# Graph layer with residual and layer norm: the output stage of one node tile moved into each pass of the edge loop

## The edit

The output stage of a node tile is done in every pass of the loop. A table made on the chip gives each pass the tile whose sums are complete; a tile that comes up again is computed and stored again, and the last store of it holds. Tiles 0 to 23 go through the loop, tile 24 (53 rows) is done behind it. ScalarE copies the tile's sums to a fixed place; TensorE multiplies them between its groups; ScalarE makes tanh of half the sum in place of the sigmoid (the output weights are halved) and copies the output out of PSUM; VectorE gates, adds the residual, takes the statistics, and finds the reciprocal root by an integer start and three Newton steps; ScalarE normalises, and SyncE loads and stores the tile's rows. The input x is now joined with the node factor in one array of rows. ScalarE's and SyncE's loops read the number of passes and the first tile of each pair.

```diff
+                def store_previous(it, done):
+                    tile = sp.snap(previous_reg, min_val=0, max_val=LIMIT - 1)
+                    sp.wait_ge(s_norm, it + 1)
+                    sp.dma_start(out_d[bass.ds(tile * P, P), :], normed[:, :]).then_inc(done, 16)
+
                 with sp.Fori(0, pairs) as v:
                     n = passes_of(sp, v)
+                    first = first_tile_of(sp, v)
                     with sp.Fori(0, n) as j:
                         it = sp.snap(reg, min_val=1, max_val=pairs * max_passes)
                         sp.reg_alu(next_pair, v + (j + 1) // n, pairs, ALU.min)
                         following = sp.snap(next_pair, min_val=0, max_val=pairs)
-                        for half in range(len(HALVES)):
-                            sp.wait_ge(s_hid_mm, it * 2 + (half + 1))
-                            load_edges(half, following)
+                        sp.wait_ge(s_hid_mm, it * 2 + 1)
+                        load_edges(0, following)
+                        tile = tile_of(sp, tile_reg, first, j)
+                        sp.wait_ge(s_fin, it)
+                        sp.dma_start(xa_t[:, :], xa_d[:, bass.ds(tile * P, P)]).then_inc(s_xa_rows, 16)
+                        sp.wait_ge(s_yv, it)
+                        sp.dma_start(rows_in[:, :], rows_d[bass.ds(tile * P, P), :]).then_inc(s_rows, 16)
+                        sp.wait_ge(s_hid_mm, it * 2 + 2)
+                        load_edges(1, following)
                         for q in range(len(INDEX_COLS)):
                             sp.wait_ge(s_prod, it * NG + 2 * (q + 1))
                             load_index(q, following)
+                        store_previous(it, s_out)
+                        sp.reg_mov(previous_reg, tile_reg)
                         sp.reg_add(reg, reg, 1)
...
+                store_previous(it, s_last_out)
+                sp.wait_ge(s_norm, it + 2)
+                sp.dma_start(out_d[full * P:n_nodes, :], last_gated[0:last_rows, :]).then_inc(s_last_out, 16)
+                sp.wait_ge(s_last_out, 32)
...
-            for b in range(len(NORM_SPLIT) - 1):
-                pool.wait_ge(s_rstd, b + 1)
-                for i in range(NORM_SPLIT[b], min(NORM_SPLIT[b + 1], NORM_DVE)):
-                    normalise(nc.gpsimd, i).then_inc(s_norm, 1)
...
+            def stage_sums(it, tile):
+
+                act.wait_ge(s_added, it * 2 + 4)
+                act.wait_ge(s_fin, it + 1)
+                for acc, sets, c in ((acc_k, COMP, 0), (acc_c, 2, COMP)):
+                    last = nc.scalar.activation(
+                        acc_t[:, c * P:(c + sets) * P].rearrange("p (s n) -> p s n", n=P),
+                        acc[:, :].rearrange("p (s n) -> p s n", n=NN)[:, :, bass.ds(tile * P, P)], ACT.Copy)
+                last.then_inc(s_staged, 1)
+
+            def gate_of(it):
+
+                act.wait_ge(s_fin, it + 2)
+                act.wait_ge(s_rows, it * 16 + 32)
+                act.wait_ge(s_yv, it + 1)
+                a = rows_in[:, FEAT:FEAT + 1]
+                nc.scalar.activation(gate_sb[:, :], out_ps[:, OUT_S:OUT_S + O_S], ACT.Tanh, scale=a)
+                nc.scalar.activation(out_sb[:, :], out_ps, ACT.Copy, scale=a).then_inc(s_gate, 1)
+
+            def normalise(it):
+                act.wait_ge(s_shift, it + 1)
+                act.wait_ge(s_out, it * 16 + 16)
+                nc.scalar.activation(normed[:, :], summed[:, :], ACT.Identity, bias=shift[:, :], scale=rstd[:, :])\
+                  .then_inc(s_norm, 1)
+
             act.wait_ge(s_ctl, 1)
-            n_it = act.value_load(passes_i[0:1, pairs:pairs + 1], min_val=pairs, max_val=pairs * max_passes)
-            with act.Fori(0, n_it) as it:
-                silu(it + 1, 0, False)
-                silu(it + 1, 1, False)
-                for u in (0, 1):
-
-                    act.wait_ge(s_agg, it * NG + (2 * NG - 1 + u))
-
-                    act.wait_ge(s_turned, it * 2 + (u + 1))
-                    nc.scalar.activation(sums_sb[:, u, :], sums_ps[u][:, 0:SUMS], ACT.Copy)\
-                      .then_inc(s_copied[u], 1)
-
-            for i in range(node_tiles):
-                rows = last_rows if i == node_tiles - 1 else P
-                act.wait_ge(s_fin, i + 1)
-                if i >= 2:
...
+            with act.register("scalar_iteration") as reg, act.register("scalar_tile") as tile_reg:
+                act.reg_mov(reg, 0)
+                with act.Fori(0, pairs) as v:
+                    n = passes_of(act, v)
+                    first = first_tile_of(act, v)
+                    with act.Fori(0, n) as j:
+                        it = counted(act, reg)
+                        silu(it + 1, 0, False)
+                        tile = tile_of(act, tile_reg, first, j)
+                        stage_sums(it, tile)
+                        silu(it + 1, 1, False)
+                        gate_of(it)
+                        for u in (0, 1):
+
+                            act.wait_ge(s_agg, it * NG + (2 * NG - 1 + u))
+
+                            act.wait_ge(s_turned, it * 2 + (u + 1))
+                            nc.scalar.activation(sums_sb[:, u, :], sums_ps[u][:, 0:SUMS], ACT.Copy)\
+                              .then_inc(s_copied[u], 1)
+                        normalise(it)
+                        act.reg_add(reg, reg, 1)
+                it = counted(act, reg)
+                act.wait_ge(s_fin, it + 2)
+                act.wait_ge(s_last_rows, 16)
+                nc.scalar.activation(last_gate[0:last_rows, :], last_out_ps[0:last_rows, OUT_S:OUT_S + O_S], ACT.Tanh,
+                                     scale=last_in[0:last_rows, FEAT:FEAT + 1]).then_inc(s_gate, 1)
+                normalise(it)
...
+            dve.wait_ge(s_const, 10)
+            low = unit_rows[:, 0:n_units].rearrange("p (v u) -> p v u", u=2)
+            link(nc.vector.tensor_tensor(reach[0][:, 0:pairs], low[:, :, 0], low[:, :, 1], ALU.min))
+            steps = [1 << k for k in range(6)]
+            assert sum(steps) >= pairs and steps[-1] <= PAD
+            for k, d in enumerate(steps):
+                a, b = reach[k % 2], reach[(k + 1) % 2]
+                link(nc.vector.tensor_tensor(b[:, 0:pairs], a[:, 0:pairs], a[:, d:d + pairs], ALU.min))
...
+            nc.vector.tensor_copy(first_tile_i[:, :], first_tile[:, :])
...
+            def gate_rows(it):
+
+                dve.wait_ge(s_gate, it + 1)
+                nc.vector.scalar_tensor_tensor(out=gated[:, 0:S_CH], in0=gate_sb[:, 0:S_CH], scalar=1.0,
+                                               in1=out_sb[:, OUT_S:OUT_S + S_CH], op0=ALU.add, op1=ALU.mult)
+                nc.vector.scalar_tensor_tensor(
+                    out=gated[:, S_CH:].rearrange("p (d k) -> p k d", k=3),
+                    in0=gate_sb[:, S_CH:].rearrange("p (k d) -> p k d", k=1).to_broadcast([P, 3, V_CH]), scalar=1.0,
+                    in1=out_sb[:, OUT_V[0]:O_ALL].rearrange("p (k d) -> p k d", k=3), op0=ALU.add, op1=ALU.mult)\
+                  .then_inc(s_gated, 1)
+                dve.wait_ge(s_gated, it + 1)
+                dve.wait_ge(s_rows, it * 16 + 16)
+                dve.wait_ge(s_norm, it + 1)
+                nc.vector.tensor_tensor(summed[:, :], gated[:, :], rows_in[:, 0:FEAT], ALU.add).then_inc(s_yv, 1)
+
+            def statistics(it):
+                dve.wait_ge(s_yv, it + 1)
+                nc.vector.bn_stats(bn[:, :], summed[:, :]).then_inc(s_stats, 1)
+
+            def aggregate():
+
+                nc.vector.bn_aggr(moments[:, :], bn[:, :]).then_inc(s_mom, 1)
+
+            def newton_step(k, r, moments):
+
+
+                half, root, t = half_var[0:r, :], rstd[0:r, :], newton[0:r, :]
+                if k == 0:
+                    return nc.vector.tensor_scalar(half, moments[0:r, 1:2], 1e-5, 0.5, ALU.add, ALU.mult)
+                if k == 1:
+                    return nc.vector.tensor_scalar(t.bitcast(I32), half.bitcast(I32), 1, None, ALU.logical_shift_right)
+                if k == 2:
+                    return nc.vector.tensor_scalar(root.bitcast(I32), t.bitcast(I32), -1.0, float(RSQRT_START),
+                                                   ALU.mult, ALU.add)
+                if k % 2 == 1:
+                    return nc.vector.scalar_tensor_tensor(out=t, in0=root, scalar=half, in1=root, op0=ALU.mult,
+                                                          op1=ALU.mult)
+                return nc.vector.scalar_tensor_tensor(out=root, in0=t, scalar=1.5, in1=root, op0=ALU.subtract,
+                                                      op1=ALU.mult)
+
+            def rsqrt(it, a, b):
+
+                for k in range(a, b):
+                    if k == 0:
+                        dve.wait_ge(s_mom, it + 1)
+                    else:
+                        dve.wait_ge(s_newton, it * NEWTON_OPS + k)
+                    newton_step(k, P, moments).then_inc(s_newton, 1)
+
+            def shift_of(it):
```

(133 more changed lines are left out.)

126 lines of the change are left out of this document (54 added, 72 removed).

## The computation

```python
h_s, h_v = s @ lin1_ws * a / 8, einsum(v, lin1_wv) * a / sqrt(32)      # a: one factor per node
w  = silu(edge_scalars @ fc_w1 / 8) @ fc_w2 / 8                         # 224 weights per edge
es, ev = h_s[edge_src], h_v[edge_src]                                   # gather of 160 floats per edge
m  = five products of w, es, ev and edge_attr
agg = segment_sum(m, edge_dst) / 4                                      # per destination node
pre_s = sc_s + agg_s @ lin2_ws * a / sqrt(96)
pre_v = sc_v + einsum(agg_v, lin2_wv) * a / sqrt(128)
gnn = concat(silu(pre_s[:, :64]), sigmoid(pre_s[:, 64:96]) * pre_v)
out = layernorm(x + gnn)                                                # over the 160 features
```

## Baseline

| what | value |
|---|---|
| time, median of 3 runs | 1116.48 us (1114.76 to 1117.0) |
| profiled execution: time, span | 1113.45 us, 1111.7 us |
| TensorE (PE) busy | 892.8 us, 80% |
| VectorE (DVE) busy | 731.7 us, 66% |
| ScalarE (ACT) busy | 140.6 us, 13% |
| GpSimd (POOL) busy | 801.7 us, 72% |
| chain that ended last | POOL 43%, issue 38%, DMA 6%, PE 4% |

### Its profile

The page is one execution under the profiler, slowest core; times in us unless marked ns, Lnnn a source line. Parts: engine busy times, 40 slices in busy tenths (PEclk is TensorE's granted clock), DMA queues, the critical chain, the costliest instruction groups (busy, mean ns, idle before and its releaser), DMA issues.

```text
span 1111.7 us, 32384 instructions
## 1 busy us (share of the span) xinstructions
PE 892.8 (80%) x10130; PEld 559.4 (50%) x10130; DVE 731.7 (66%) x1959; ACT 140.6 (13%) x314; POOL 801.7 (72%) x843
## 2 busy tenths in 40 slices
PE   8787788877878888887887778777887888778894
PEld 7354444544545444444554445444544554445594
DVE  5667666676666666666676666666666666666574
ACT  6110111101001110111011101110110111011122
POOL 5777777777777777777777777777777777777423
PEclk9889998999899998989989998998999889998997
DMA  8333334333343333334333333334334333333402
GB/s 248 84 84 99 97 86 103 83 101 85 98 101 85 101 84 100 96 87 101 85 101 84 99 100 83 100 83 100 87 98 102 83 101 84 99 99 85 113 8 72
DMA packets 109733, 105.31 MB, mean 95 GB/s; under 512 B 58002, under 2 KB 88252, under 8 KB 109724
## 3 DMA queue, kind: packets, MB, share of 16 engines
q0 software_dynamic: 38880, 66.14, 23.7%
q1 hardware_dynamic: 67164, 36.12, 12.6%
q10 hardware_dynamic: 3680, 2.94, 0.9%
HBM read 101.07 MB, written 4.05 MB: 95 GB/s over the span
## 4 chain that ended last, share of the span: by engine, by line
POOL 43%; issue 38%; DMA 6%; POOLq 4%; PE 4%; DVE 2%; DVEq 0%; ACT 0%; SPq 0%; ACTq 0%
POOL arena L384 42%; DMA arena<-h_table,index 5%; PE bank L845 3%; POOLq L248 2%; DVE arena L578 1%; POOL arena L269 1%; POOLq L377 1%; POOLq L392 1%; DMA index<-src_dram 0%; PE bank L735 0%; DMA acc_k<-xb_dram 0%; PE bank L737 0%; DVE arena L569 0%; POOLq L369 0%; POOLq L252 0%
## 5 line engine op out<-in xcount | busy, mean ns | idle before, releaser
L384 POOL DMA_INDIRECT arena<-h_table,index x812 | 772.5, 951 | 259.7 <-issue 240.4
L778 PE MATMUL bank<-arena,selector 128*32 128x160 f32 (+2 forms) x6496 | 380.5, 339 | 163.2 <-DVE arena L578 162.0
L778 PEld LDWEIGHTS bank<-arena,selector 128*32 128x32 f32 x6496 | 237.9, 112 | 259.0 <-DVE arena L578 224.9
L569 DVE TENSOR_TENSOR arena<-bank,arena 128x256 f32<-128x256 f32 x464 | 181.1, 390 | 258.7 <-DMA arena<-h_table,index 229.1
L578 DVE TENSOR_TENSOR arena<-bank,arena 128x288 f32<-128x288 f32 x812 | 334.5, 448 | 0.0
L758 PE MATMUL bank<-weights,hidden 64*128 64x224 f32 x1632 | 239.3, 410 | 0.0
L758 PEld LDWEIGHTS bank<-weights,hidden 64*128 64x128 f32 x1632 | 150.7, 204 | 132.4 <-issue 110.0
L748 PE MATMUL bank<-edges,weights 128*128 128x512 f32 x236 | 149.1, 719 | 37.8 <-DMA edges<-edges_dram 35.4
L440 ACT ACTIVATE hidden<-bank 128x512 f32<-128x512 f32 x118 | 64.2, 544 | 681.3 <-PE bank L748 681.3
L608 DVE TENSOR_TENSOR selector<-arena,attr 128x1024 f32<-128x1024 f32 x116 | 126.8, 1093 | 24.7 <-DVE arena L595 18.7
L595 DVE TENSOR_TENSOR arena<-iota,rel 128x256 f32<-128x256 f32 x116 | 44.9, 387 | 56.8 <-issue 56.8
(11 more groups left out here) (62 smaller groups left out, 210.8 us busy)
## 6 DMA issues: line engine op xcount, KB each, us to landing
edges<-edges_dram SPq DMA_DIRECT2D x59, 256.0 KB, 2.8
arena<-h_table,index POOLq DMA_INDIRECT x812, 2.7
edges<-edges_dram SPq DMA_DIRECT2D x59, 192.0 KB
index<-src_dram SPq DMA_DIRECT2D x177, 2.0 KB
attr<-attr_dram SPq DMA_DIRECT2D x60, 28.0 KB
arena<-x_dram SPq DMA_DIRECT2D x1, 1120.0 KB, 6.1
index<-src_dram SPq DMA_DIRECT2D x59, 1.0 KB
h_table<-arena ACTq DMA_DIRECT2D x1, 880.0 KB, 5.0
```

The costliest lines, as they stand in the source:

```text
L384: pool.indirect_dma_start(out=gathered[0:rows, j, :], out_offset=None, in_=table, in_offset=bass.IndirectOffsetOnAxis(ap=index[g // 2][0:r ...
L569: nc.vector.tensor_tensor(products[:, g, 0:n, AT_ES:].rearrange("p t (a c) -> p t a c", a=2)[:, :, :, 0:S_CH], wv[:, :, 0:2 * S_CH].rearra ...
L778: last = nc.tensor.matmul(sums_ps[ab][c * WINDOW:(c + 1) * WINDOW, to:to + count * length], selector[:, j * P + c * WINDOW:j * P + (c + 1) ...
```

## On the chip

The edit cost 31.1% of the run time.

The changed kernel takes 1461.89 us (median of 4 runs, 1461.46 to 1467.15) against 1116.74 us: 1.311 times the time before, 95% interval 1.309 to 1.314. The profiled execution has a span of 1465.3 us, the one before 1111.7.

What follows compares the result with a forecast made beforehand. A cycle through SyncE's two new waits was to bound the loop at 21.5 us a pass over GpSimd's 17.5: 58 x 4.0 = +232 us, minus 45, 1116 + 187, about 1300 us, range 1180 to 1400.

Steps and rivals of the forecast that it cites:

- the stretch on TensorE from the first hidden half to the end of the second turn: Term of the pass cycle on TensorE: first hidden half to the end of the second turn, 2.9 us.
- GpSimd's gathers, 17.5 us a pass: Inside the loop before: 14 gathers per pass, 0.951 us each and 0.30 us between them, set the pace over 58 passes.
- a cycle through SyncE's two new waits: SyncE's waits for normalisation before the store and for residual rows feed TensorE: 21.5 us a pass over GpSimd's 17.5, +232 us.
- the part behind the loop: Last group sum to the end: 62.6 us removed, one tile behind the loop needing about 14 us.
- the tables: Ahead of the loop: the tables cost about 3 us, leaving a net -45 us with the shorter tail.
- copies, normalisation, store and table read: Before the load of the edges' first half: about 2.7 us, added to 4.7 us from last sum group to hidden half.
- the output products: Term of the pass cycle on TensorE: output products, 30.2/25, 1.2 us.
- The stretch from the second hidden half to the last group sum: TensorE at the end of the pass cycle: 4.4 us, with the output products' 1.2 us a separate term.
- Sums, gating and the landing of the second half: Middle of the pass cycle: sums added and three gating steps 1.8 us; edges landing, with issues ahead, 3.2 us.
- hand-overs: Between the terms of the pass cycle: they raise the sum from 20.9 to 21.5 us.
- The strongest other case: In the loop, TensorE's slack swallows both waits, gathers keep 17.5 us, only the tail goes: about 1072 us; faster 0.10.

Runs made afterwards that it cites:

- the loads in order: Changed kernel with the store one pass later, the edges' second half right behind the first, residual rows behind the second index load: 1137.57 us, 1.024.

## Afterwards

### Why the prediction was right in direction and too small

The forecast was 1300 us and the kernel took 1461.9 us, 345 us more than before. (Below, a hidden half is TensorE's product of one half of the edges with the first layer's weights, a group sum its product with the selector, a turn its transposition of a unit's sums, and the residual rows are a tile's rows of x, which VectorE adds to the gated output.) The mechanism came out as forecast. What failed is the size of one term of the pass: the stretch on TensorE from the first hidden half to the end of the second turn was put at 2.9 us and took 5.05 us, because it was read from a pass in which TensorE had its full clock.

The main cause of the 345 us: the loop's next edges are loaded by SyncE, which works in program order, and the change put waits for the output stage in front of those loads, at the end of a pass (the store of the normalised rows, which waits for a normalisation that ScalarE does behind its copies of the last group sum) and before the second half of the edges (the residual rows). TensorE's in-order stream then stands still for them, so that TensorE, ScalarE, SyncE, the DMA, TensorE and VectorE take turns where they had overlapped: 24.3 us a pass against the gathers' 17.5. The loads themselves were no slower: 256 KB of edges landed 2.7 us behind their issue, 2.8 before. With the store alone moved one pass later the kernel took 1157.1 us in place of 1461.9; with the second half of the edges alone moved ahead, 1301.0; with both, and the residual rows behind the second index load, 1137.6; and with the first half loaded a pass ahead as well, 1085.7 us, 2.4% less than the 1111.9 us of the kernel before (this last edit holds only where every pair takes one pass, as here). The savings overlap (305 us, 161 us, and 324 us with both and the residual rows moved), which fits waits that lie on one cycle. That last kernel does all of the added work, so the work is not what cost the time.

Point by point:

- That GpSimd's gathers, 17.5 us a pass, set the loop before, and that a cycle through SyncE's two new waits would take their place: right. Idle GpSimd time in front of gathers rose from 259.7 to 642.1 us.
- That the part behind the loop shrinks from 62.6 to about 14 us: right in size, 63.8 to 14.1. The 62.6 was counted from a load that waits for the last group sum and was issued 1.2 us after its end.
- That the tables cost 3 us ahead of the loop: wrong. VectorE made them while the h table was still being stored, and the first gather starts at 25.0 us, 25.4 before; it waited for the h table in both.
- That copies, normalisation, store and table read put 2.7 us in front of the first half of the edges, 7.4 us from the last group sum to the hidden half: right, 7.5.
- That the stretch from the first hidden half to the end of the second turn takes 2.9 us: this is the term that failed most, 5.05 us measured. In the changed kernel TensorE's granted clock was 0.50 there, behind 5.0 us of idleness, and two products of 512 columns took 2.07 us, not 1.12. The profile of the kernel before had it already: in the pass right ahead of the one that was read, the same stretch took 5.04 us at 0.50, behind idle stretches of no more than 1.5 us, and over all passes the two products took 1.62 us on average (95.3 us over 59 pairs), not 1.12. One pass was taken for the rule. With TensorE's wait for the first half filled with products that nobody reads, it stayed at 1.00 there and the kernel took 1395.8 us, 66 less, although the clock then fell behind the second wait. The Trainium skill, TensorE: Matmul & The Clock Gate, section on the HAM clock gate, says that the throttled state is the default and that activity releases it, with the two levels 1.2 and 2.4 GHz; the trace agrees, with 0.50 behind the idle time and 1.00 later in the same pass.
- That the output products take 1.2 us: mis-read. The page's line of 30.2 us held only the products from one of the accumulators and left out those from x and from the other. The stretch from the second hidden half to the last group sum, 4.4 + 1.2 by the forecast, takes 6.25 us (1395.15 to 1401.40).
- Sums, gating and the landing of the second half: 5.0 us forecast, 5.45 measured. The Trainium skill, DMA: Bandwidth & Descriptors, section on the anatomy of a DMA on the GpSimd path, puts a fixed cost of about 2 us on a transfer, most of it the receipt of the last write. These loads are issued by SyncE, and their medians are near it all the same: a first half of 256 KB lands 2.7 us behind its issue, and 2 KB of indices 2.0 us. By these two a smaller load would have shortened the wait by 0.7 us at most, an estimate.
- The sum: 20.9 us of terms and 0.6 us for hand-overs, 21.5 us a pass, against 24.3 measured. The four stretches came out 0.1, 2.15, 0.45 and 0.65 us longer than forecast, 3.35 together, and needed no hand-overs on top: 2.8 us too little in 58 passes is 162 us, the miss of 1461.9 against 1300 us. The low clock's 2.15 us are most of it.
- The strongest other case, that TensorE's slack takes up both waits (1072 us), failed on order and not on amount: TensorE was busy 72% of the span, and its idle time was the wait itself.

What the added work does cost shows only when the waits are gone. With the loads in order but the first half of the edges still behind SyncE's end of pass, the pass was 18.8 us, and leaving out eight of VectorE's nine root operations took 40 us off (1097.4 us): VectorE's small operations lie on that cycle. With the first half a pass ahead all that was left was somewhat longer gathers.

Open: how the 161 us that came back with the second half early divide between overlap and clock (the first half's products kept their 1126 ns, 1129 before that edit, so the clock of that stretch had no part in it), and whether a store issued from another engine's queue would serve as well; it was not tried.

### What to carry to other kernels

Before work goes from behind a loop into it, write down the program order of every engine, the one that issues the DMAs above all, and ask of each new wait which later loads stand behind it and who needs them next; a load for the next pass must not follow a wait for the end of this one. Busy shares do not show this: close the cycle from wait to wait and compare it with what sets the pass now. Before a term is read from one pass, compare that pass with the mean of its instructions by shape: here one pass gave 1.12 us for two products that took 1.62 us on average. Price work on the new cycle at the low clock where the profile before has passes at it, and sum every group of a line, not the first that the page prints.

### What the runs showed of the hardware

- TensorE's granted clock changed within one pass of 24 us: 0.50 for the 5.05 us behind an idle stretch of 5.0 us, and 1.00 in the stretch that began 5.45 us later. With that idle stretch filled it was 1.00 there, and 0.61 over the 4.4 us behind the next wait of 2.5 us.
- A long gap was not needed: in the kernel before, with TensorE busy 80% of the span, the clock was 0.50 (1018.10 to 1021.00) behind idle stretches of 1.49 and 0.63 us, and 1.00 in the next pass (1035.65) behind 1.38 and 0.64 us. What decides between the two is not settled by these runs. A product of 512 columns took 901 ns on average before and 927 ns in the fastest variant, against 641 ns where TensorE was kept busy ahead of it and 1129 ns in the changed kernel.
- A store issue, an attribute load and two table reads by SyncE took 3.6 us (1378.25 to 1381.81) before the next load was issued; the read of a second table, all that the change adds between the attribute load and the edges, makes that step 2.6 us, 1.9 before (1030.97 to 1032.84).
- The same 812 gathers took 951 ns each before, 975 ns in the fastest variant and 993 ns with one root operation, with a median of 946 ns in all: single gathers grew, up to 1.98 us (1.53 before). Over 812 gathers the 24 ns are 19.5 us, the whole of what that variant's gathers take longer from first to last (1039 against 1020 us). Why they grew is not settled.
